# Second normalisation split between VectorE, TensorE and ScalarE, with the rows for the router turned back afterwards

**Profile.** How to read it: one execution, slowest core, us unless ns; L and a number is a source line. 1 busy time by engine, 2 the same in 40 slices (tenths; PEclk the granted TensorE clock), 3 DMA queues, 4 the chain that set the end, 5 groups by cost and what they waited for, 6 DMA issues and landing times.

```text
span 211.8 us, 5105 instructions
## 1 busy us (share of the span) xinstructions
PE 157.5 (74%) x1347; PEld 119.4 (56%) x1347; DVE 146.0 (69%) x606; ACT 111.2 (52%) x297; POOL 128.4 (61%) x169
## 2 busy tenths in 40 slices
PE   0542666369859899999902999999999999989100
PEld 0121554355444455544402999999999999953000
DVE  2999999999994829698030976687668767510592
ACT  2290523458625463444400688888888888853100
POOL 3536367765458887788770057777777777770250
PEclk9999999976988999999985699999999999999955
DMA  6939991001002120112212222322222222103923
GB/s 196 344 108 259 379 389 59 25 26 29 26 25 78 50 89 28 61 52 88 90 50 63 46 71 61 83 69 70 73 76 61 65 75 52 37 8 91 320 87 99
DMA packets 22408, 20.97 MB, mean 99 GB/s; under 512 B 3038, under 2 KB 17634, under 8 KB 22394
## 3 DMA queue, kind: packets, MB, share of 16 engines
q1 hardware_dynamic: 19680, 15.81, 24.8%
q0 software_dynamic: 2272, 4.24, 6.1%
q10 hardware_dynamic: 442, 0.76, 1.1%
HBM read 13.85 MB, written 6.35 MB: 95 GB/s over the span
## 4 chain that ended last, share of the span: by engine, by line
PE 34%; POOL 23%; DVE 16%; issue 15%; DMA 8%; SPq 1%; ACT 0%; DVEq 0%; POOLq 0%
POOL expert_rows L404 14%; PE psY L1197 9%; PE psG L1197 8%; DMA w_raw<-expert_results 3%; POOL gd L369 3%; PE psU L1184 2%; PE psU L1183 2%; PE psU L1182 2%; POOL rstd L375 2%; DMA expert_results<-pq,to_row 2%; DVE stats L650 2%; DMA fst<-in_first 1%; POOL rows L380 1%; PE psT L1168 1%; DMA expert_rows<-rows,pos 1%
## 5 line engine op out<-in xcount | busy, mean ns | idle before, releaser
L457 POOL DMA_INDIRECT expert_results<-pq,to_row x39 | 38.8, 995 | 21.2 <-issue 9.8
L404 POOL DMA_INDIRECT expert_rows<-rows,pos x32 | 34.4, 1076 | 10.5 <-issue 8.8
L525 ACT ACTIVATE hs<-psU,par 128x512 f32<-128x512 f32 x32 | 21.9, 687 | 21.8 <-PE psU L1082 21.8
L586 ACT ACTIVATE hs<-psU,b_now 128x128 f32<-128x128 f32 x80 | 22.8, 368 | 16.8 <-PE psU L1184 14.2
L951 DVE COPY gs<-w1hl 128x1024 f16 x39 | 17.5, 449 | 10.0 <-issue 10.0
L1197 PE MATMUL psY<-gd,hs 128*128 128x128 f32 x160 | 22.2, 282 | 0.0
L1094 PE MATMUL psY<-hs,w_raw 128*128 128x512 f32 x42 | 22.0, 613 | 0.0
L1197 PE MATMUL psG<-gd,hs 128*128 128x128 f32 x152 | 21.1, 282 | 0.0
L1197 PEld LDWEIGHTS psY<-gd,hs 128*128 128x128 f32 x160 | 19.4, 192 | 0.0
L1197 PEld LDWEIGHTS psG<-gd,hs 128*128 128x128 f32 x152 | 18.5, 192 | 0.0
L961 DVE COPY gd<-w_raw 128x512 f32 x39 | 16.8, 432 | 0.0
(11 more groups left out here) (213 smaller groups left out, 466.9 us busy)
## 6 DMA issues: line engine op xcount, KB each, us to landing
w_raw<-in_w SPq DMA_DIRECT2D x20, 256.0 KB, 6.8
xg<-expert_rows SPq DMA_DIRECT2D x39, 65.0 KB, 1.8
mtab<-modulation SPq DMA_DIRECT2D x8, 256.0 KB, 5.3
x_sb<-in_x SPq DMA_DIRECT2D x4, 256.0 KB, 5.5
rows<-rows SPq DMA_DIRECT2D x8, 128.0 KB, 2.2
w_raw<-expert_results SPq DMA_DIRECT2D x4, 256.0 KB, 5.3
w_raw<-expert_results SPq DMA_DIRECT2D x2, 512.0 KB, 6.8
expert_results<-pq,to_row POOLq DMA_INDIRECT x39, 2.2
```

The lines of the kernel that those rows point to most:

```text
L404: g.indirect_dma_start(rows_dram, bass.IndirectOffsetOnAxis(ap=pos[:, n:n + 1], axis=0), rows[:, i, k, :], None).then_inc(s_sent, 16)
L457: g.indirect_dma_start(back_dram, bass.IndirectOffsetOnAxis(ap=to_row[:, n:n + 1], axis=0), yg[:, n, :], None, bounds_check=T * TOPK - 1, ...
L525: s.activation(hs[:, u % 4, :], sharedU[u % 2][:], ACT.Gelu, bias=p_("b1")[:, r:r + 1], scale=1.0 / WSCALE).then_inc(act_done, 1)
L586: last = s.activation(hs[:, n, ch * P:ch * P + P], routedU[n][:, ch * P:ch * P + P], ACT.Gelu, bias=b1_now[:, n, ch:ch + 1], scale=1.0 / W ...
```

**Starting point.**

- profiled execution: 213.67 us, span 211.8 us
- busy: PE 157.5, VectorE 146.0, ScalarE 111.2, GpSimd 128.4 us
- VectorE in 35 to 45 and in 45 to 55 us: 9.85 and 9.79 us busy
- TensorE in 35 to 45 and in 45 to 55 us: 5.46 and 8.10 us busy, granted clock 0.83 in both
- GpSimd dispatch, L404, 32 transfers: 34.4 us busy, mean 1,076 ns, 14% of the chain of waits
- first dispatch starts, last one ends: 63.03 us, 109.86 us (0.30 us of issue follows)
- TensorE between the shared and the routed experts: idle 9.47 us, for the first routed rows
- first routed matmul, last routed result: 116.32 us, 188.09 us

**Reference program.**

```python
# x: 8 batches x 256 positions x 128 features, float32
sa, ca, ga, sb, cb, gb = modulation of the batch (each 8 x 128)
h = layernorm(x) * (1 + ca) + sa
x = x + ga * ssm(h)                    # diagonal complex recurrence over 256 positions
h = layernorm(x) * (1 + cb) + sb       # the second normalisation
gates = h @ rW + rb                    # 8 experts, best 2 of them, softmax of the two
y = mean of 2 shared experts(h) + sum over the 2 chosen experts(h)
out = x + gb * y
```

**Change tried.** The second normalisation on VectorE becomes one operation per tile, (x - mean) * rstd, placed between `pq` and the statistics of the following batch. Two fp32 transposes per batch follow (`turn_normal`); ScalarE applies the per-feature scale and shift behind them, once into fp16 and once into fp32 (`affine2`); GpSimd takes the remainder for all eight batches, in its step before `demodulate` instead of after it. Gates and shared experts use these halves. TensorE turns them back to rows (`turn_back`) and ScalarE copies the rows for the scatter (`rows_back`). The modulation table that is spread over the partitions has two vectors in place of four. `choose` and `place` stand one step earlier, and some weight casts move.

```diff
-STEPS = BATCH + 5
+STEPS = BATCH + 4
@@ GpSimd
-            for n in range(BATCH + 2):
+            for n in range(BATCH + 3):
                 if 0 <= n - 2 < BATCH:
                     inverse_deviation(n - 2)
+                if 0 <= n - 3 < BATCH:
+                    low(n - 3)
                 if DVE_TURNS <= n < BATCH:
                     demodulate(n)
                 if n == 0:
                     gated_C(1)
                 if n == BATCH - 1:
                     ratio(0)
-                if 0 <= n - 3 < POOL_LOW:
-                    low(n - 3)
                 if n + 2 < BATCH:
                     gated_C(n + 2)
-                if n in (2, 3):
-                    shared_low(n - 2)
+                if n in (1, 2):
+                    shared_low(n - 1)
                 if n == BATCH:
-                    dispatch(0, range(0, 2))
-            dispatch(0, range(2, 3))
-            ratio(1)
-            dispatch(0, range(3, QT))
+                    dispatch(0, range(0, 1))
+                if n == BATCH + 1:
+                    dispatch(0, range(1, 2))
+                if n == BATCH + 2:
+                    ratio(1)
+            dispatch(0, range(2, QT))
@@ GpSimd, low(b)
-                pool.wait_ge(hi_done, b + 1)
-                g.tensor_tensor(halves[:, i2, 0, D:2 * D], h2[:, b % 2, :, :], halves[:, i2, 0, 0:D], ALU.subtract).then_inc(lo_done, 1)
+                pool.wait_ge(hT_done, b + 1)
+                g.tensor_tensor(h2T[:, 1, tok], hT32[:, b % 2, :], h2T[:, 0, tok], ALU.subtract).then_inc(lo_done, 1)
@@ ScalarE
+            def affine2(b):
+                act.wait_ge(tx_done, b + 1)
+                if b >= 2:
+                    act.wait_ge(lo_done, b - 1)
+                s.activation(h2T[:, 0, SEQ * b:SEQ * b + SEQ], psT2[:, 0:SEQ], ACT.Identity, bias=sbT[:, b:b + 1],
+                             scale=cb1T[:, b:b + 1])
+                s.activation(hT32[:, b % 2, :], psT2[:, 0:SEQ], ACT.Identity, bias=sbT[:, b:b + 1],
+                             scale=cb1T[:, b:b + 1]).then_inc(hT_done, 1)
+
+            def rows_back(b):
+                act.wait_ge(tb_done, b + 1)
+                s.activation(halves[:, TB * b:TB * b + TB, 0, 0:2 * D],
+                             psGh[:, 0:2, :], ACT.Copy).then_inc(rows_done, 1)
@@ ScalarE, the loop over n
-                if 0 <= n - 3 < BATCH:
-                    high(n - 3)
                 if n + 1 < BATCH:
                     affine(n + 1)
                 if n + 2 < BATCH:
                     norm1(n + 2)
+                if 0 <= n - 3 < BATCH:
+                    affine2(n - 3)
                 if 0 <= n - 4 < BATCH:
-                    turned(n - 4)
-                if n >= 1 and high_k < NE:
+                    gates(n - 4)
+                    rows_back(n - 4)
+                if n in (1, 2, 10, 11) and high_k < NE:
                     weights_high(high_k)
                     high_k += 1
@@ VectorE
+                if 0 <= r - 1 < BATCH:
+                    normal2(r - 1)
                 if rest:
                     dve.wait_ge(x2_done, r + 1)
-            def norm2(b):
-
-                dve.wait_ge(s_mt[b], 16)
+            def normal2(b):
+
+                dve.wait_ge(rstd2_done, b + 1)
+                if b >= 2:
+                    dve.wait_ge(tx_done, b - 1)
                 for j in range(TB):
                     i = TB * b + j
-                    last = stt(xh2[:, j, :], x2[:, i, :], mv2[:, i, 0:1], mtab[:, b, 2, :], ALU.subtract, ALU.mult)
-                step(last)
...
-                for j in range(TB):
-                    last = stt(h2[:, b % 2, j, :], xh2[:, j, :], rstd2[:, TB * b + j:TB * b + j + 1], mtab[:, b, 1, :],
-                               ALU.mult, ALU.add)
-                last.then_inc(h2_done, 1)
+                    last = ts(xh2[:, b % 2, j, :], x2[:, i, :], mv2[:, i, 0:1], rstd2[:, i:i + 1], ALU.subtract, ALU.mult)
+                last.then_inc(xh2_done, 1)
-                if n in (8, 10, 12):
-                    place((n - 8) // 2)
-                if n == 8:
+                if n in (7, 9, 11):
+                    place((n - 7) // 2)
+                if n == 7:
                     weights(0)
-                if POOL_LOW <= n - 3 < BATCH:
-                    low(n - 3)
-                if 0 <= n - 2 < BATCH:
-                    norm2(n - 2)
...
-                if n in (7, 9, 11):
-                    choose((n - 7) // 2)
+                if n in (6, 8, 10):
+                    choose((n - 6) // 2)
@@ TensorE
+            def turn_normal(b):
+                pe.wait_ge(xh2_done, b + 1)
                 if b >= 1:
-                    pe.wait_ge(h2T_done, b)
-                for k in range(2):
-                    for j in range(TB):
-                        last = tr(psT2h[:, k, P * j:P * j + P], halves[:, TB * b + j, 0, D * k:D * k + D], ident16[:])
-                last.then_inc(t2_done, 1)
+                    pe.wait_ge(hT_done, b)
+                for j in range(TB):
+                    last = tr(psT2[:, P * j:P * j + P], xh2[:, b % 2, j, :], c_("ident"))
+                last.then_inc(tx_done, 1)
+
+            def turn_back(b):
+                pe.wait_ge(lo_done, b + 1)
+                for j in range(TB):
+                    tok = slice(P * (TB * b + j), P * (TB * b + j) + P)
+                    for k in range(2):
+                        last = tr(psGh[:, j, P * k:P * k + P], h2T[:, k, tok], ident16[:])
+                last.then_inc(tb_done, 1)
@@ TensorE, the loop over n
-                if 0 <= n - 4 < BATCH:
-                    turn2(n - 4)
                 if n + 1 < BATCH:
                     turn1(n + 1)
                 if 0 <= n - 1 < BATCH:
                     read_out(n - 1)
                 if n + 1 < BATCH:
                     project(n + 1)
-                if 0 <= n - 5 < BATCH:
-                    gate(n - 5)
+                if 0 <= n - 3 < BATCH:
+                    turn_normal(n - 3)
+                if 0 <= n - 4 < BATCH:
+                    gate(n - 4)
+                    turn_back(n - 4)
```

More of the change, by code:

```diff
@@ L95, in program @@
     rows_dram = nc.dram_tensor("expert_rows", [NE * RG + P, ROW], I32, kind="Internal").ap()
-    mod_dram = nc.dram_tensor("modulation", [BATCH, 4 * D], F32, kind="Internal").ap()
+    mod_dram = nc.dram_tensor("modulation", [BATCH, 2 * D], F32, kind="Internal").ap()
     back_dram = nc.dram_tensor("expert_results", [T * TOPK, D], F32, kind="Internal").ap()
@@ L124, in program @@
         rot = sb("rot", [P, 2, SEQ])
-        mod8, clamp = sb("mod8", [BATCH, 4, D]), sb("clamp", [BATCH, 2, 2, D])
+        mod8, clamp = sb("mod8", [BATCH, 2, D]), sb("clamp", [BATCH, 2, 2, D])
         ca1T, saT = sb("ca1T", [P, BATCH]), sb("saT", [P, BATCH])
+        cb1T, sbT = sb("cb1T", [P, BATCH]), sb("sbT", [P, BATCH])
         CTga = sb("CTga", [P, 3, D])
-        mtab = sb("mtab", [P, BATCH, 4, D])
+        mtab = sb("mtab", [P, BATCH, 2, D])
         stats, mv1, mv2 = sb("stats", [P, NT, 6]), sb("mv1", [P, NT, 2]), sb("mv2", [P, NT, 2])
@@ L131, in program @@
         ve2, rstd2 = sb("ve2", [P, NT]), sb("rstd2", [P, NT])
-        xh1, xh2 = sb("xh1", [P, 2, TB, D]), sb("xh2", [P, TB, D])
+        xh1, xh2 = sb("xh1", [P, 2, TB, D]), sb("xh2", [P, 2, TB, D])
         h1T, pq, gs, gd = sb("h1T", [P, 2, SEQ]), sb("pq", [P, 2, 2, SEQ]), sb("gs", [P, 2, 2, SEQ]), sb("gd", [P, 2, 2, SEQ])
-        h2 = sb("h2", [P, 2, TB, D])
+        hT32 = sb("hT32", [P, 2, SEQ])
         rows = sb("rows", [P, NT, TOPK, ROW], I32)
@@ L163, in program @@
         psU0, psU1, psT1, psV, psA, psT2, psY, psG = (ps(n) for n in ("psU0", "psU1", "psT1", "psV", "psA", "psT2", "psY", "psG"))
-        psT2h = psT2[:].bitcast(F16).rearrange("p (k t) -> p k t", k=4)
+        psGh = psG[:].bitcast(F16).rearrange("p (k t) -> p k t", k=4)
+        GATES = 2 * SEQ // 2
         sharedU, sharedY = [psU0, psU1], [psY, psA]
@@ L183, in program @@
             sem(n) for n in ("xh1_done", "t1_done", "h1T_done", "v_done", "pq_done", "scan_done", "gd_done", "at_done", "x2_done"))
-        ve2_done, rstd2_done, h2_done, hi_done, lo_done, t2_done, h2T_done, gate_done, gate_copied = (
-            sem(n) for n in ("ve2_done", "rstd2_done", "h2_done", "hi_done", "lo_done", "t2_done", "h2T_done",
+        ve2_done, rstd2_done, xh2_done, tx_done, hT_done, lo_done, tb_done, rows_done, gate_done, gate_copied = (
+            sem(n) for n in ("ve2_done", "rstd2_done", "xh2_done", "tx_done", "hT_done", "lo_done", "tb_done", "rows_done",
                              "gate_done", "gate_copied"))
-        gd_first, lo_late = sem("gd_first"), sem("lo_late")
+        gd_first = sem("gd_first")
         whi_done, wlo_done, b2_done = sem("whi_done"), sem("wlo_done"), sem("b2_done")
@@ L218, in program @@
         FRONT_UNITS = 2 * (STEPS - 6)
-        def low_of(b):
-            return (lo_done, b + 1) if b < POOL_LOW else (lo_late, b - POOL_LOW + 1)
         def turned_back(b):
@@ L287, in _ @@
```

(95 more changed lines are left out.)

**Outcome.** Run time went up by 2.4%.

The changed kernel takes 219.05 us (median of 4 runs, 217.56 to 219.64) against 213.88 us for the kernel before beside it: ratio 1.0241, 95% interval 1.0192 to 1.0289, 5.2 us slower. The profiled execution has 219.64 us and a span of 217.8 us.

What follows compares the result with a forecast made beforehand. VectorE paced the front before; now a once-per-step loop of 6.3 us plus hand-overs binds steps 4 to 7, adding 4 us less up to 2. About 2 us later in sum: 216.3 us, range 209.5 to 221.

Steps and rivals of the forecast that it cites:

- VectorE sets the pace before, and its own step falls by about 2 us, to 3.3: Front: VectorE 98% busy, step 5.31 us; second normalisation of 2.47 us shrinks to about 0.5, its own step to about 3.3.
- A loop over ScalarE, GpSimd and TensorE: Front, once per step: affine passes, remainder, demodulation, read-out, projection and transposes sum to 6.3 us plus hand-overs, against 5.31.
- the loop's four times 1.0 us, up to 2 fall away: Front steps 4 to 7: the loop adds 4 us, less up to 2 where TensorE is quicker than in the rows.
- The first two steps give back nothing much: Front's first two steps, free of the loop: almost no gain, as the first remainder must wait for the first turn.
- The first dispatch (scatter of routed rows) near 65 us: End of front: first dispatch near 65 us instead of 63.03; first weights need GpSimd's power behind the last demodulation.
- the 32 transfers set the end, 1.26 us each: From first dispatch on: 32 transfers, 1.26 us each with issue, mixed with last remainders, set the end; all following shifts.

**Why the prediction missed the size.**

The main cause of the loss is a ring of waits through four in-order queues, closed once per step of the front stage: TensorE turns the normalised batch behind its read-out and projection, ScalarE makes two affine passes from it, GpSimd takes the fp16 remainder (what rounding to fp16 leaves) and only then demodulates (multiplies the scans by the rotating factors), and TensorE's next read-out waits for that demodulation. With this remainder put back behind the demodulation, and nothing else, the changed kernel took 213.23 us instead of 219.05: 5.8 us come back, and the time is that of the kernel before (ratio 0.9998, 0.9962 to 1.0034). With the turn put ahead of the read-out instead, which opens the ring on TensorE, it took 214.44 us. The same order of remainder and demodulation in the kernel before, where the remainder waits for rows of an earlier step, cost 1.1 us and left the steps at 5.3 us.

The Trainium skill, in "Perfetto Trace Analysis", section "Tensor Engine Instruction (MATMUL, LD_WEIGHTS)", says that VectorE, ScalarE and GpSimd take their instructions in strict order; the trace agrees, as GpSimd stood 3.48 us with the demodulation behind a waiting remainder.

The prediction point by point (216.3 us forecast, about 2 us more than before; 219.05 measured, 5.2 more):

- *VectorE sets the pace before, and its own step falls by about 2 us, to 3.3.* Half right. Its normalisation fell from 2.47 to 0.59 us where nothing disturbed it. But with the ring opened by putting the remainder back, two steps in which VectorE was busy throughout (8.47 of 8.54 us) took 4.27 us each, only 1.0 less than the 5.31 before: behind a demodulation on GpSimd the two normalising operations took 1.52 us.
- *A loop over ScalarE, GpSimd and TensorE takes 6.3 us and hand-overs, against 5.31 now.* Right as a mechanism. From turn to turn the four rounds took 6.61, 7.25, 7.26 and 4.82 us (the last one has no projection), 25.94 in all, 4.6 more than the 21.31 of four steps before.
- *Of the loop's four times 1.0 us, up to 2 fall away, since TensorE may be quicker than in the rows used.* This step failed: there was nothing to take off. TensorE's read-out took 1.95 to 2.08 us in three of the four rounds, each time after waiting over 3 us for GpSimd and at a granted clock of 0.50 to 0.56, and 1.16 in the last, at 1.00. GpSimd's two operations took 2.77 us, start to start, instead of 1.87 in the longest round. The loop's term was +4.6, not +2 to +4.
- *The first two steps give back nothing much.* Wrong: the residual of the third batch came 2.0 us earlier. By luck this and the item above nearly cancel: 4.6 less 2.0 is near the 2 us of the forecast.
- *The first dispatch (scatter of routed rows) near 65 us, behind the last demodulation and the power on GpSimd that the first routing weights need.* This step failed most. The path to the weights was the right one: the power ended at 64.41 and the weights at 65.03, 3.0 us later than before. But VectorE had stood 3.95 us for that power with the next batch's residual behind it in its queue, and that batch's residual and statistics, GpSimd's deviation and a remainder all had to follow before the dispatch could start. It started at 68.88, 3.85 us behind the weights, where it had been 0.97 before: 2.9 us that the prediction put at nothing. With the first weights put one step later, behind that residual, the kernel took 217.61 us, not clear of the noise of 219.05; with the ring opened as well it took 211.62, against 213.23 with the ring opened alone.
- *From there the 32 transfers set the end, 1.26 us each, and all behind them shifts.* Right: 0.96 and 0.30 of issue. From first start to last end they take 49.69 us instead of 48.10: two remainders of 0.67 us that VectorE did before lie among them, and the transfers themselves sum to 35.1 us instead of 34.4. This 1.6 us was named and not sized.

So the sign came from the right wait, but the size missed. In the profiled executions, 6.0 us apart, the forecast of 2 us lacked 1.0 up to the first weights, 2.9 from there to the first dispatch and 1.6 among the transfers; 1.4 came back in the final gather and sum, which vary by as much from kernel to kernel.

Where the gain of VectorE went: in the changed kernel it fell from 25.45 to 18.47 us busy in 30 to 56 us and waited instead. The Trainium skill's "Perfetto Trace Analysis", section "Identifying the Most-Contended Engine", says to improve the engine with the highest occupancy first. In the front stage that was VectorE, 9.85 of 10 us busy in 35 to 45 us, and it was improved here; only with the ring and the weights' stall both taken out did the time fall below that of before, to 0.988 of it.

**What to carry to other kernels.**

Before work moves from one engine to others in a software pipeline, draw the waits of one step through every in-order queue it touches and look for a ring: add up its durations, hand-overs included, and compare that with the step. An instruction that waits for a long chain belongs behind the work of its queue that others wait for. And when steps are brought forward, ask whether the last of their inputs comes earlier too, or the engine will stand waiting with other work behind it.

**What was not expected of the hardware.**

GpSimd's operations grew where they began beside VectorE's scans: the remainder took 1.13 us, starting 0.01 us after a scan of 0.67, and 0.67 us with VectorE idle; the demodulation 1.63 and 1.18. Where GpSimd had begun first, VectorE stretched: its pair of normalising operations took 1.52 us at 35.16 in the kernel with the remainder put back, 0.4 us after a demodulation had begun, and 0.59 alone. The Trainium skill, in "SBUF — State Buffer", section "Who interferes with whom", says that an operation of VectorE with two inputs in SBUF, or in a mode that uses two ports, contends with GpSimd for a shared pair of SBUF ports, and that whoever issues first holds the pair while the other blocks. The trace agrees in that each engine is seen to grow behind the other; the remainder's growth of 0.46 us is less than the 0.67 of the scan, and no row shows the mode of the normalising pair.

TensorE's read-out of eight fp32 matmuls took 2.04 to 2.08 us in 18 to 34 us, where the granted clock reads 1.00 (2.4 GHz), as long as at 52.58, where it reads 0.50 (1.2 GHz); at 65.50, where it reads 1.00 again, it took 1.13 us. What sets this was not tried.
